# Attention scores of seven sequences as two fp32r passes over stacked high and low parts

## The diff under test

For sequences 1 to 7 the projected queries and keys are split: ScalarE writes them as float32 (`qk_full`) and as fp32r high parts, and GpSimd writes the low parts (`lo`, in place of `qB`). Eight DMAs per half-sequence, 112 in all, then spread them over partitions, so that each head has 32 of its own, 16 with high and 16 with low parts: `q_stack` and `k_stack` in the same order, `k_cross` with high and low exchanged. A score block is then two fp32r matmuls with 32 rows, `q_stack` by `k_stack` (high x high and low x low) and `q_stack` by `k_cross` (the two mixed products), in place of one float32 matmul. The host orders the channels of Wq and Wk by head parity. Sequence 0 keeps the float32 scores. The step lists of all engines are written anew; on TensorE the first score step now comes before the second projection (`qk`).

```diff
-        "qk warmA*3 qk s v s qk s abs_sum qk s v s mT bias_row s warmA*3 s warmA*3 s warmA av s mT warmB*3 s qk "
+        "qk warmA*4 s warmA*2 qk s warmA v s qk s abs_sum qk s bias_row v warmA*3 mT warmA*3 s warmA*4 s warmA*4 "
...
+        qk_full = sb("qk_full", [P, 2, 2, S])
+        qk_parts = sb("qk_parts", [P, 2, 2, 2, S], F32R)
+        q_stack, k_stack, k_cross = (sb(n, [P, 2, EC, 2, S], F32R) for n in ("q_stack", "k_stack", "k_cross"))
...
+            def stack(i, c):
+                n = i + 1
+                sp.wait_ge(full_lo_ok, 2 * i + c + 1)
+                if n - 2 > 0:
+                    sp.wait_ge(mm_st, UNITS * (n - 2) + 4 * c + 4)
+                of = qk_parts[:, (2 * n + c) % 2].bitcast(F32)
+                for a in range(2):
+                    half = slice(64 * a, 64 * a + 64)
+                    for tile, at in ((q_stack, 0), (k_stack, 1)):
+                        sp.dma_start(tile[:, n % 2, c, a, :].bitcast(F32), of[half, at]).then_inc(stack_in[c], D)
+                    for part in range(2):
+                        sp.dma_start(k_cross[part:P:2, n % 2, c, a, :].bitcast(F32), of[half, 1, 1 - part])\
+                            .then_inc(stack_in[c], D)
...
+            def low_parts(i, c):
+                b = (2 * (i + 1) + c) % 2
+                pool.wait_ge(full_hi_ok, 2 * i + c + 1)
+                pool.tensor_tensor(out=qk_parts[:, b, :, 1, :], in0=qk_full[:, b], in1=qk_parts[:, b, :, 0, :].bitcast(F32),
+                                   op=ALU.subtract).then_inc(full_lo_ok, 1)
...
+            def high_parts(i, c):
+                n = i + 1
+                g = 2 * n + c
+                act.wait_ge(kq_ok, g + 1)
                 if n - 1 > 0:
-                    act.wait_ge(mm_st, UNITS * (n - 2) + 4 * c + 4)
...
+                    act.wait_ge(stack_in[c], STACK_DMAS * D * (n - 1))
+                act.activation(qk_parts[:, g % 2, :, 0, :], qk_full[:, g % 2], ACT.Copy).then_inc(full_hi_ok, 1)
...
-                    if m % 4 == 0:
+                    if m % 4 == 0 and m < UNITS:
                         pe.wait_ge(kq_ok, m // 4 + 1)
-                    if m % 4 == 2:
+                    if m % 4 == 0 and m >= UNITS:
+                        pe.wait_ge(stack_in[m // 4 % 2], STACK_DMAS * D * (m // UNITS))
+                    if m % 4 == 2 and m < UNITS:
                         pe.wait_ge(qB_ok, m // 4 + 1)
...
+                    n, c, a = unit // UNITS, unit // 4 % 2, unit // 2 % 2
+                    if n == 0:
+                        at = slice(HW * j, HW * j + (HW if a else DH))
+                        return [((q_odd if a else q_all)[at, c, :], k_all[at, c, :])]
+                    at = slice(HW * j, HW * j + HW)
+                    return [(q_stack[at, n % 2, c, a, :], tile[at, n % 2, c, a, :]) for tile in (k_stack, k_cross)]
...
-                if has_max:
-                    for h, j in heads:
-                        row_max(h, j, late, every, 0, True)
                 others = [(h, 2 * (s % 2) + h) for h in range(2)]
-                if has_st:
-                    for h, j in others:
-                        score(h, j, early, every, 0, True)
...
+                for i in range(2):
+                    if has_max:
+                        passes(row_max, m, heads, late, every, 0, True, i)
+                    if has_st:
+                        passes(score, s, others, early, every, 0, True, i)
+                for i in range(2):
+                    if has_max:
+                        passes(row_max, m, heads, early, early, S, False, i)
+                    if has_st:
+                        passes(score, s, others, late, late, S, False, i)
```

More of the change, by code:

```diff
@@ L44 @@
 PARTS = {"qk": 2, "kq": 2, "qB": 2, "maxr": 8, "least": 2, "negmax": 2, "mT": 2, "nmT": 2, "exp": 8, "sel": 8, "av": 4, "y": 2,
-         "div": 2, "ynT": 2, "ynT_hi": 2, "ynT_lo": 2}
+         "div": 2, "ynT": 2, "ynT_hi": 2, "ynT_lo": 2, "hi": 2, "lo": 2, "stk": 2}
 BY_HALF = ("proj z0 stats0 aggr0 pow0 norm0 h1T h1T_copy score sc softmax rsum pT p2T xav z1 stats1 aggr1 pow1 norm1 "
@@ L51 @@
     "tensor":
[8 rows of a table removed]
-    "scalar":
[L61 to L66, removed]
[4 rows of a table removed]
@@ L71 @@
-    "vector":
[L72 to L76, removed]
[7 rows of a table removed]
@@ L84 @@
-    "gpsimd":
[L85 to L92, removed]
[8 rows of a table added]
@@ new lines @@
+        "ffn ",
+    "scalar":
+        "xT_hi w_hi kq w_hi*2 xT_hi kq w_hi v_copy xT_hi kq hi kq hi v_copy xT_hi nmT exp*4 nmT exp kq exp hi "
+        "exp ynT_hi exp nmT exp kq exp hi v_copy xT_hi exp ynT_hi exp nmT exp kq exp hi norm0 exp h1T_copy "
+        "ynT_hi exp nmT softmax exp kq hi exp xT_hi exp p2T v_copy exp nmT ynT_hi exp kq exp hi norm1 exp h2T_hi "
+        "ynT_hi exp nmT exp kq hi exp norm0 v_copy exp xT_hi h1T_copy exp nmT ynT_hi softmax exp kq hi p2T exp*3 "
+        "nmT ynT_hi exp kq exp hi norm0 v_copy exp norm1 h1T_copy exp nmT h2T_hi xT_hi exp ynT_hi softmax exp kq "
+        "hi exp p2T ynT_hi exp nmT exp kq exp hi norm0 v_copy exp norm1 h1T_copy exp nmT ynT_hi h2T_hi exp "
+        "softmax kq exp hi exp p2T exp nmT ynT_hi exp kq exp hi norm0 v_copy exp h1T_copy norm1 exp nmT ynT_hi "
+        "h2T_hi exp softmax exp p2T ynT_hi exp nmT exp*2 norm1 exp h2T_hi ynT_hi exp*2 nmT exp norm0 exp "
+        "h1T_copy ynT_hi exp norm0 exp h1T_copy softmax p2T ynT_hi softmax p2T norm1 norm0 h2T_hi h1T_copy norm0 "
+        "softmax h1T_copy p2T norm1 softmax h2T_hi p2T norm1 h2T_hi norm1 h2T_hi ",
@@ new lines @@
+    "vector":
+        "xT_lo w_lo*3 maxr abs_part maxr w_lo maxr*2 least tern_scale tern_sign maxr bias_copy tern_sign "
+        "tern_join maxr*3 least maxr*3 y maxr least ynT maxr*3 y maxr least ynT maxr z0 maxr stats0 aggr0 maxr y "
+        "maxr least ynT maxr sc maxr rsum maxr*2 least y maxr z1 ynT stats1 maxr aggr1 maxr y z0 maxr least ynT "
+        "h2T_lo maxr stats0 z2 maxr stats2 aggr0 maxr y aggr2 maxr ynT least maxr sc maxr rsum norm2 y maxr z0 "
+        "maxr least z1 maxr ynT stats1 aggr1 maxr stats0 aggr0 maxr y maxr ynT least maxr sc h2T_lo maxr y rsum "
+        "maxr ynT z2 stats2 maxr least aggr2 z0 maxr stats0 z1 maxr aggr0 stats1 maxr aggr1 y norm2 maxr least "
+        "maxr ynT sc maxr h2T_lo rsum maxr z2 stats2 maxr least y z0 maxr ynT stats0 z1 maxr aggr2 aggr0 stats1 "
+        "aggr1 maxr norm2 y maxr least maxr ynT sc maxr h2T_lo y maxr ynT rsum z2 maxr least z1 stats2 maxr "
[4 rows of a table added]
@@ new lines @@
+    "gpsimd":
+        "qB xT_lo qB xT_lo lo negmax lo bias*2 xT_lo bias sel*3 negmax sel*3 lo div negmax sel ynT_lo sel*3 lo "
+        "div xT_lo negmax ynT_lo sel*3 pow0 sel lo div negmax sel ynT_lo sel bias sel lo sel xT_lo negmax sel "
+        "div sel ynT_lo sel pow1 sel lo div sel negmax ynT_lo sel*2 pow0 lo sel div bias negmax xT_lo sel ynT_lo "
+        "sel pow2 sel lo sel div sel negmax sel ynT_lo pow1 sel pow0 sel lo div bias negmax sel*2 xT_lo ynT_lo "
+        "sel div sel lo negmax pow2 sel ynT_lo sel*2 pow0 sel pow1 lo sel negmax div bias sel ynT_lo sel*2 lo "
+        "sel negmax div sel ynT_lo sel pow2 pow0 sel lo pow1 sel negmax div bias sel ynT_lo sel div sel ynT_lo "
+        "sel negmax sel pow1 sel div sel ynT_lo sel negmax sel pow0 sel div sel pow0 ynT_lo sel pow2*2 sel div "
+        "ynT_lo pow1 pow0*2 pow1 pow2 pow1*2 pow2*3 ",
@@ L93 @@
     "sync":
         "load_xT load_w load_vecs load_w*2 load_xT copy_masks load_w*2 load_bp load_x load_ctx load_x load_ctx "
-        "load_x load_ctx load_xT*5 load_x load_xT load_ctx load_x*2 load_ctx store load_x store load_ctx*2 "
-        "load_x store*2 load_ctx store*5 ",
+        "load_x load_ctx load_xT*3 stk*2 load_xT stk*2 load_xT load_x stk*2 load_ctx load_xT stk load_x stk "
+        "store stk load_ctx load_x stk*2 load_ctx load_x store stk*2 load_x load_ctx store stk load_ctx store*6 ",
@@ L185, in decoder_layer @@
         xT_lo = sb("xT_lo", [P, 2, EC, S], F32R)
-        q_all = sb("q_all", [P, 2, EC, S])
-        k_all = sb("k_all", [P, 2, EC, S])
-        q_odd = sb("q_odd", [P, 2, EC, S])
+        q_all = sb("q_all", [P, EC, S])
+        k_all = sb("k_all", [P, EC, S])
+        q_odd = sb("q_odd", [P, EC, S])
+        qk_full = sb("qk_full", [P, 2, 2, S])
+        qk_parts = sb("qk_parts", [P, 2, 2, 2, S], F32R)
+        q_stack, k_stack, k_cross = (sb(n, [P, 2, EC, 2, S], F32R) for n in ("q_stack", "k_stack", "k_cross"))
         v_ext = sb("v_ext", [P, 2, T, HEADS, HW])
@@ L237, in decoder_layer @@
         D = 16
+        STACK_DMAS = 8
         w_in = [sem(f"w_in{i}") for i in range(5)]
@@ L258, in decoder_layer @@
         cst, vcst, idle_ok = sem("cst"), sem("vcst"), sem("idle_ok")
+        full_hi_ok, full_lo_ok, stack_in = sem("full_hi_ok"), sem("full_lo_ok"), [sem(f"stack_in{i}") for i in range(EC)]
         masks_ok, half_ok, sign_ok = sem("masks_ok"), sem("half_ok"), sem("sign_ok")
@@ L343, in _ @@
```

(61 more changed lines are left out.)

## The program it belongs to

```python
q = split(x @ Wq.T + bq)
k = split(x @ Wk.T + bk)
v = split(x @ Wv.T + bv)
attn = jnp.einsum('bhsd,bhtd->bhst', q, k) * scale
attn = jnp.where(causal[None, None], attn, -inf)
attn = jax.nn.softmax(attn, axis=-1)
y = jnp.einsum('bhst,bhtd->bhsd', attn, v)
...
x = _layernorm(x + y @ Wp.T + bp)
x = _layernorm(x + xattn(x, ctx_1024))
x = _layernorm(x + ffn(x, weight))
```

## Baseline

| What | Value |
|---|---|
| median of 3 runs | 226.31 us (222.98 to 226.68) |
| profiled execution, its own time | 225.78 us |
| its span on the slowest core (core 4) | 224.0 us (the cores: 219.7 to 224.0) |
| TensorE matmul busy | 209.2 us, 93% |
| TensorE weight load busy | 159.3 us, 71% |
| VectorE busy | 158.0 us, 71% |
| GpSimd busy | 128.5 us, 57% |
| ScalarE busy | 122.2 us, 55% |
| DMA | 9.35 MB, queue q1 13.9% of 16 engines' span |
| chain that ended last | TensorE 77%, VectorE 8%, GpSimd 4%, DMA 3%, ScalarE 2% |

### Profiler output for the unedited kernel

The page is one execution under the profiler, slowest core; times in us unless marked ns, Lnnn a source line. Parts: engine busy times, 40 slices in busy tenths (PEclk is TensorE's granted clock), DMA queues, the critical chain, the costliest instruction groups (busy, mean ns, idle before and its releaser), DMA issues.

```text
span 224.0 us, 6701 instructions; the slowest of 8 cores (219.7 to 224.0 us)
## 1 busy us (share of the span) xinstructions
PE 209.2 (93%) x2640; PEld 159.3 (71%) x2640; DVE 158.0 (71%) x387; ACT 122.2 (55%) x240; POOL 128.5 (57%) x226
## 2 busy tenths in 40 slices
PE   7699998999999999999999999999999999998870
PEld 2488855767768777878787879787877768666530
DVE  5341654554486559866998698689888988668884
ACT  4423343456536764775368647755846484763530
POOL 7332476456649755784489548546855565455232
PEclk9955999999999999999999999999999999999999
DMA  6891010000110101200210012010111100100102
GB/s 136 246 263 57 3 47 4 3 1 3 51 47 3 50 0 31 50 0 3 70 56 4 1 50 78 0 31 0 50 51 47 31 3 1 50 1 4 46 1 94
DMA packets 8417, 9.35 MB, mean 42 GB/s; under 512 B 889, under 2 KB 6722, under 8 KB 8386
## 3 DMA queue, kind: packets, MB, share of 16 engines
q1 hardware_dynamic: 8386, 8.92, 13.9%
HBM read 6.77 MB, written 2.10 MB: 40 GB/s over the span
## 4 chain that ended last, share of the span: by engine, by line
PE 77%; DVE 8%; POOL 4%; issue 3%; DMA 3%; ACT 2%; SPq 1%; POOLq 0%; ACTq 0%; DVEq 0%
PE ps_max L877 22%; PE ps_head L746 17%; PE ps_av L937 10%; PE ps_tail L746 5%; PE ps_tail L993 3%; PE ps_st L888 3%; PE ps_tail L976 3%; DMA w_raw<-in_weights 3%; PE ps_tail L754 3%; PE ps_max L883 3%; PE ps_tail L1009 2%; PE ps_st L894 2%; DVE bnst L684 2%; POOL xt L428 2%; POOL rstd L436 1%
## 5 line engine op out<-in xcount | busy, mean ns | idle before, releaser
L620 DVE TENSOR_REDUCE rowmax<-ps_max 128x6 f32<-128x768 f32 x64 | 61.0, 953 | 35.6 <-PE ps_max L883 35.2
L498 ACT ACTIVATE probs<-ps_st 128x768 f32<-128x768 f32 x64 | 51.9, 811 | 45.8 <-PE ps_st L894 45.6
L378 POOL TENSOR_SCALAR_AFFINE_SELECT probs<-probs 128x512 f32<-128x512 f32 x64 | 40.9, 639 | 33.7 <-ACT probs L498 33.4
L877 PE MATMUL ps_max<-k_all,q_all 16*128 16x256 f32 (+1 forms) x256 | 31.0, 360 | 1.4 <-ACT negmax_t L490 0.7
L877 PE MATMUL ps_max<-k_all,q_odd 32*128 32x256 f32 (+1 forms) x256 | 29.6, 348 | 0.9 <-DVE rowmax L620 0.9
L877 PEld LDWEIGHTS ps_max<-k_all,q_all 16*128 16x128 f32 x256 | 23.5, 192 | 9.1 <-issue 5.6
L888 PE MATMUL ps_st<-q_all,k_all 16*128 16x256 f32 (+1 forms) x256 | 29.9, 347 | 0.0
L888 PE MATMUL ps_st<-q_odd,k_all 32*128 32x256 f32 (+1 forms) x256 | 29.5, 347 | 0.0
L436 POOL TENSOR_TENSOR rstd<-vareps,neg_half 128x2 f32<-128x2 f32 (+1 forms) x27 | 18.2, 674 | 18.1 <-DVE negmean L699 10.1
L937 PE MATMUL ps_av<-probs,v_ext 128*32 128x128 f32 (+1 forms) x512 | 27.0, 332 | 0.2 <-POOL probs L378 0.2
L877 PEld LDWEIGHTS ps_max<-k_all,q_odd 32*128 32x128 f32 x256 | 22.2, 185 | 7.1 <-DVE rowmax L620 2.1
(11 more groups left out here) (142 smaller groups left out, 485.1 us busy)
## 6 DMA issues: line engine op xcount, KB each, us to landing
xT_raw<-in_xT SPq DMA_DIRECT2D x8, 256.0 KB, 3.1
xt<-in_x SPq DMA_DIRECT2D x8, 256.0 KB, 2.8
out<-o_sb SPq DMA_DIRECT2D x7, 256.0 KB, 2.2
w_raw<-in_weights SPq DMA_DIRECT2D x5, 256.0 KB, 5.6
ctx_sb<-in_ctx SPq DMA_DIRECT2D x8, 77.0 KB
ctxT<-in_ctxT SPq DMA_DIRECT2D x8, 77.0 KB
out<-o_sb SPq DMA_DIRECT2D x2, 128.0 KB, 1.7
mask_rows<-mask_rows SPq DMA_DIRECT2D x3, 16.0 KB, 5.3
```

The source lines that it names most:

```text
L378: pool.affine_select(out=part, in_=part, compare_op=ALU.is_ge, fill=0.0, base=0, pattern=[[0, 4], [1, P]], channel_multiplier=-1).then_inc ...
L498: act.activation(probs[:, g % 2, r].rearrange("p b h q -> p h b q"), ps_st[:, :].rearrange("p (h b q) -> p h b q", h=2, b=4)[:, :, 0:3], A ...
L620: dve.tensor_reduce(rowmax[:, g % 2, r // 2, 2 * (r % 2):2 * (r % 2) + 2, :], ps_max[:, :].rearrange("p (h w) -> p h w", h=2)[:, :, 0:3 * ...
L877: return pe.matmul(ps_max[:, 512 * h + at:512 * h + at + keys.stop - keys.start], q[:, queries], key[:, keys], start=start, stop=False, sk ...
```

## Timing with the edit

The kernel now needs 4.0% less time.

The changed kernel takes 215.13 us (median of 4 runs, 214.66 to 215.71), the kernel before 224.83 us beside it (222.98 to 226.68). The ratio is 0.960, with a 95% interval of 0.9523 to 0.9678: faster by about 4%. Medians here take in all executions; ratios leave out those in which one half of the chip ran over 1% longer at a lower granted clock, or which lie over 1.5% above the kernel's fastest.

What follows compares the result with a forecast made beforehand. The prediction took TensorE to bound the kernel where the change acts, until VectorE becomes the limit. It summed 226.3 - 10.5 (shorter score steps) + 2.5 (waits) to about 218 us, range 209 to 229 us.

Steps and rivals of the forecast that it cites:

- TensorE bounds the stage: Middle of the kernel: TensorE, busy 19.92 of 20 us, is the limit, so shorter score steps shorten the span until VectorE limits.
- The size of a step's gain: Score steps on TensorE: 0.19 us saved a step, taken between 0.13 and 0.30, giving 10.5 us in 56 steps.
- the sum that gave 0.13: Score step's 256-column passes: 2 x (0.20 - 0.135) = 0.13 us saved, nothing on 128 columns; 7 us in 56 steps.
- The strongest way to the other side: Score steps: 128-column fp32r passes at 0.20 us lose 2 x 0.10 and win 0.13; 56 steps cost 4 us, about 231.
- The 2.5 us given back: Score stage: waits from ScalarE's fourteen copies, 112 small DMAs and less cover for VectorE's row maxima cost 2.5 us.
- Side costs off the path: GpSimd: fourteen products of 0.93 us become fourteen subtractions of about 1.28 us, 5 us more, off the path.

## Review

### Why the prediction was right in its direction and its time, and where its steps were off

The main cause of the measured outcome is the shorter pass: as two fp32r passes, a score step of TensorE takes 0.79 us instead of 1.03, and with the float32 matmul put back into the otherwise changed kernel, cores at full clock go from 212.3 to 223.4 us. A second cause, worth about 2.3 of the 9.7 us here, sits at the start and acts through the clock of the slowest core.

- **TensorE bounds the stage.** This held. It was busy 19.92 of 20 us in the middle before, and the two passes put alone into the kernel before, without stacking or new lists, brought cores at full clock from 219.7 to between 211.0 and 212.5 us. Only from 160 to 180 us is VectorE now the busier engine, 18.86 of 20 us against 18.68.
- **The size of a step's gain: mis-sized.** The prediction took 0.19 us a step, between 0.13 (nothing on 128 columns) and 0.30 (all passes halved), 10.5 us in 56 steps. The step fell by 0.24 us, 13.4 us in 56 steps. From start to start the two passes with 256 columns fell from 0.43 and 0.22 us to 0.32 and 0.11, so 0.11 us each; the sum that gave 0.13 had 0.065 each. Its 0.135 us for an fp32r pass was the mean of a projection's twelve and so holds the first one's 0.23 us; the others start about 0.12 us apart. The first pass with 128 columns gave 0.05 us, the second nothing, and the mask's product took back 0.03.
- **What became of it: luck in the number.** The score stage (first to last exponential) shrank by 10.6 us, 166.3 to 155.7. So 10.5 came out near the truth only because a larger gain per step met a loss of 2.8 us inside the stage that the prediction had not put there. TensorE's busy time in the stage fell by 11.8 us (163.4 to 151.6) and its idle time rose by 1.2 us (2.9 to 4.1), so part of the loss is new waiting; the rest was not traced. With the row maxima read from half the columns the changed kernel's stage took 153.3 us, 2.4 us less, but what that would give the kernel before was not measured, so VectorE's share of the loss is not shown.
- **The strongest way to the other side** was an fp32r pass of 128 columns as long as 0.20 us. It did not come: the two passes with 128 columns take 0.05 and 0.10 us, where float32 took 0.10 and 0.10. (By its own figures this way leads to 226.3 + 3.9, about 230 us, not 231.)
- **The 2.5 us given back** were booked to waits of the score steps. What a core at full clock loses outside the stage is 3.2 us, in two other places: its first exponential starts 1.2 us later (27.6 instead of 26.4), and the part behind the last one takes 29.0 us instead of 27.0. The tail is 29.0 us with float32 scores in the new lists too, and 27.0 with the short passes in the old ones, so it belongs to the rewritten lists and side work, not to the passes; which of the two was not separated. Together, 13.4 less 2.8 in the stage less 3.2 outside it is the 7.4 us that such a core gains.
- **Side costs off the path.** GpSimd's subtraction was put at 1.28 us and takes 1.294. The 112 DMAs show in no wait of TensorE. Beside that, the changed kernel at full clock (212.3 us) ends no earlier than the kernel before with the passes alone (211.0 to 212.5): the stacking, which brings in the low parts, and the new lists together bring a core nothing in time.
- **The step that was missing: the slowest core.** The sum took the whole time as if every core had run the middle of the profiled one, and put the start at nothing. A core at full clock gains 219.7 - 212.3 = 7.4 us; the time fell by 9.7. On the slowest core of the kernel before, TensorE idles 1.8 us ahead of its second projection, and the granted clock is 0.50 or near it from 12 to 22 us, which ends that core at 224.0 us; another core idles as long at about the same time, keeps 1.00 and ends at 219.9. Four of the eight cores show a lower clock before 25 us; of the changed kernel's, in two profiled executions on two chips, none does. With 15 of its 25 early dummies taken out again, five of eight cores lost their clock, most around 28 us, and ended up to 5 us later than those that kept it. So the dummies are shown to guard the clock; what the early score step adds is not. On that second chip, where the kernel before had cores at 228.8 and 229.4 us, the same change brought it from about 230.9 to 214.5 us, so there the clock gave about as much as the passes.

On float32, the Trainium skill, "FP8 and Floating Point Precision", section "TensorE Precision Notes", says that a true FP32 product is four passes, high and low parts of both operands multiplied with each other. The trace shows two records for a float32 matmul, not four, and agrees in time: the second record of 256 columns lasts 0.22 us to the next start, twice the 0.11 us of the second fp32r pass. The change makes the four products in two such passes by stacking parts along the rows.

On the clock, the Trainium skill, "TensorE: Matmul & The Clock Gate", section "What's actually happening", says that a gate halves the array's clock according to how busy TensorE has been of late. The traces agree in part: three stretches at 0.50 came behind ones in which TensorE had waited (0.00 of 1 us busy, 0.17 of 2 us, 1.47 of 2 us), but a core of the kernel before with the same 0.00 of 1 us kept 1.00, so these rows do not say which wait costs the clock.

### What to carry to other kernels

Where TensorE bounds a stage with float32 products of short contraction, look at the rows that stand empty: high and low parts stacked there buy the four products in two passes, and the time follows the passes. Price a pass from start to start, not from the mean of a group that holds its first, and look for the give-back at both ends of the stage. On several cores read every core's granted clock from the first microsecond on: behind a single wait of 1.8 us the slowest core lost its clock and 4 us here, while another core lost nothing behind the same wait. Such a gap is a risk that differs from core to core and from execution to execution, and it is worth filling, as the dummy matmuls did here, if that opens no new gap behind it.

### What the runs showed of the hardware that was not expected

- A lost clock costs far more than the gap ahead of it: of two cores idle for 1.8 us at about the same time in one execution, one kept 1.00 and ended at 219.9 us, the other ran at 0.50 for 10 us and ended at 224.0. It falls on other cores in other executions (cores 0, 4, 5 and 6 in this one; in another, cores 0, 1, 5 and 6 ended at 225.3 us or more, with a lower mean clock). What decides which core loses it is not shown.
- Four row groups load weights and run fp32r passes side by side, and a step with 128-column passes still gains: 0.05 us for the first. The second stays at 0.10 us; the mask's weights load behind it, but whether that is why was not tested.
- With 112 more DMAs from one queue, 2.1 to 2.4 us each from issue to landing (medians), the DMA engines were about half busy between 60 and 160 us (0.46 to 0.51 by stretch, 0.07 to 0.13 before) without ending a listed wait of TensorE.
